# Attention over 39 feature tokens: fp32 tokens kept once, and products on four 64x64 pieces of the array

## What was changed

Tokens stay in one fp32 tensor `x`, and the fp32r parts of tokens and weights, the block-diagonal copy and the masks are gone. Each product works on a 64x64 piece of the array, (a, b) being row half a and column half b. Samples lie on halves a, then b, then a xor b as they pass from tokens to scores, values and mixing. Attention weights have 103 rows (two blocks of 39 tokens at partitions 0 and 64) and are transposed with a matrix that packs them; one plain copy takes the result. Maxima and subtraction are one instruction each for a chunk, not two. Layers share one pair of PSUM banks for the sum (`ps_y`), values and the last layer's worth share `ps_val`, and tokens and turned weights share `ps_t`. The gathers stay as they were. Core of the diff:

```diff
+HALF = P // 2
+QROWS = HALF + F
+HALVES = (slice(0, HALF), slice(HALF, P))
+PIECES = ((0, 0), (1, 1), (0, 1), (1, 0))
+def tokens_at(k):
+    return slice(HALF * k, HALF * k + F)
...
-        x_hi = [sb(f"x_hi{n}", [P, G, TOK], F32R) for n in range(L)]
-        x_lo = [sb(f"x_lo{n}", [P, G, TOK], F32R) for n in range(L)]
-        x_diag = [sb(f"x_diag{n}", [P, G, J, T, F]) for n in range(L)]
-        mix = [sb(f"mix{n}", [TOK, G * H, J, T, F]) for n in range(L - 1)]
+        x = [sb(f"x{n}", [P, 2, 2, TOK]) for n in range(L)]
+        vals = [sb(f"vals{n}", [QROWS, 2, J, H, E]) for n in range(L - 1)]
+        probs = [sb(f"probs{n}", [QROWS, BLOCKS, 2, HALF]) for n in range(L)]
+        turned = [sb(f"turned{n}", [QROWS, J, H, 2, F]) for n in range(L - 1)]
...
-                def by_parts(out, w_parts, x_parts, stop=True):
-                    for k, (w, x) in enumerate(((0, 0), (0, 1), (1, 0))):
-                        last = nc.tensor.matmul(out, w_parts[w], x_parts[x], start=(k == 0), stop=(stop and k == 2), skip_group_check=True)
...
                 def project_keys(n, c):
+                    for h in range(H):
+                        for half in HALVES:
+                            last = nc.tensor.matmul(ps_key[half, 0, h * 2 * TOK:(h + 1) * 2 * TOK], key_w[half, n, h, :],
+                                                    x[n][half, c % 2].rearrange("p b x -> p (b x)"),
...
                 def score(n, c):
-                    for g in range(groups_in(c)):
-                        for j in range(J):
-                            k = (g * J + j) * H * F
-                            last = nc.tensor.matmul(ps_s[0:QROWS, k:k + H * F], x_diag[n][:, g, j, :, :].rearrange("p t q -> p (t q)"),
-                                                    keys[n][:, g, j, :, :].rearrange("p h k -> p (h k)"),
+                    for j in range(J):
+                        for a, b in PIECES:
+                            last = nc.tensor.matmul(ps_s[tokens_at(b), a ^ b, j * H * F:(j + 1) * H * F],
+                                                    x[n][HALVES[a], c % 2, b, j * F:(j + 1) * F],
+                                                    keys[n][HALVES[a], b, j, :, :].rearrange("p h k -> p (h k)"),
...
+                def project_values(n, c):
+                    for j in range(J):
+                        for a, b in PIECES:
+                            last = nc.tensor.matmul(ps_val[tokens_at(a ^ b), b, j * H * E:(j + 1) * H * E],
+                                                    x[n][HALVES[a], c % 2, b, j * F:(j + 1) * F],
+                                                    val_w[HALVES[a], n, :, :].rearrange("p h e -> p (h e)"),
...
+                def project_worth(c):
+                    for h in range(H):
+                        for a, b in PIECES:
+                            to = ps_val[tokens_at(b), a ^ b, 0:J * H * F].rearrange("p (j h k) -> p j h k", j=J, h=H)
+                            last = nc.tensor.matmul(to[:, :, h, :], out_w[HALVES[a], h, :],
+                                                    x[last_l][HALVES[a], c % 2, b, :].rearrange("p (j k) -> p j k", j=J),
...
+                def turn_probs(n, c):
+                    for r in range(BLOCKS):
+                        last = nc.tensor.transpose(ps_t[0:QROWS, 0, r * 2 * F:r * 2 * F + QROWS],
+                                                   probs[n][:, r, :, :].rearrange("p u k -> p (u k)")[:, 0:QROWS], packed[:])
+                def residual(n, c):
+                    for a, b in PIECES:
+                        last = nc.tensor.matmul(ps_y[HALVES[b], a ^ b, 0:TOK], res_w[HALVES[a], n, :], x[n][HALVES[a], c % 2, b, :],
+                                                start=True, stop=False, skip_group_check=True)
+                def mix(n, c):
+                    pe.wait_ge(base_done[n], c + 1)
+                    for j in range(J):
                         for h in range(H):
-                            for t in range(T):
-                                last = nc.tensor.matmul(ps_y[n][E * t:E * (t + 1), g * TOK:(g + 1) * TOK], vals[n][:, g, t, h, :],
-                                                        mix[n][:, g * H + h, :, t, :],
+                            for a, b in PIECES:
+                                u = a ^ b
+                                last = nc.tensor.matmul(ps_y[HALVES[b], u, j * F:(j + 1) * F], vals[n][tokens_at(u), b, j, h, :],
+                                                        turned[n][tokens_at(u), j, h, b, :],
...
-                def spread(n, c, js=range(J)):
-                    for j in js:
-                        last = nc.scalar.activation(mix[n][:, 0:k, j, :, :].rearrange("p n t q -> p n (t q)"), mix_t[:, 0:k, 0:QROWS],
-                                                    ACT.Copy, scale=same[0:TOK, j:j + 1])
+                def take_turned(n, c):
+                    act.wait_ge(t_done[n], c + 1)
+                    copy(turned[n][:].rearrange("p j h b q -> p (j h b q)"), ps_t[0:QROWS, 0, 0:BLOCKS * 2 * F]).then_inc(t_ready[n], 1)
...
-                def low_part(n, c):
...
-                    for g in range(groups_in(c)):
-                        nc.vector.tensor_reduce(top[n][:, g].rearrange("p j h -> p (j h)"),
+                    nc.vector.tensor_reduce(top[n][:], ps_s[0:QROWS, :, 0:BLOCKS * F].rearrange("p u (r k) -> p u r k", k=F),
+                                            AX, ALU.max).then_inc(top_ready[n], 1)
...
+                for a in (halves, pairs, partial, partial_skip, ps_s, ps_val):
+                    nc.vector.memset(a[:], 0.0)
```

More of the change, by code:

```diff
@@ L84, in recsys_attention @@
         mixed_w = sb("mixed_w", [E, H, T, E])
-        out_w = sb("out_w", [P, H, T, F])
+        out_w = sb("out_w", [P, H, F])
         skip_w = sb("skip_w", [P, F])
[L87 to L91, removed]
+        fin_b = sb("fin_b", [ZROWS, 1])
         ident = sb("ident", [P, P])
-        same = sb("same", [P, J])
-        halves = sb("halves", [P, T])
+        packed = sb("packed", [QROWS, QROWS])
+        halves = sb("halves", [P, T, G])
+        pairs = sb("pairs", [QROWS, T])
         cat_sb = sb("cat_sb", [CAT_ROWS, COLS + 1], I32)
@@ L131, in recsys_attention @@
[L131 to L138, removed]
+        x = [sb(f"x{n}", [P, 2, 2, TOK]) for n in range(L)]
+        keys = [sb(f"keys{n}", [P, 2, J, H, F]) for n in range(L)]
@@ new lines, in recsys_attention @@
+        vals = [sb(f"vals{n}", [QROWS, 2, J, H, E]) for n in range(L - 1)]
+        probs = [sb(f"probs{n}", [QROWS, BLOCKS, 2, HALF]) for n in range(L)]
+        top = [sb(f"top{n}", [QROWS, 2, BLOCKS]) for n in range(L)]
+        den = [sb(f"den{n}", [QROWS, BLOCKS, 2]) for n in range(L)]
+        inv = [sb(f"inv{n}", [QROWS, BLOCKS, 2]) for n in range(L)]
+        turned = [sb(f"turned{n}", [QROWS, J, H, 2, F]) for n in range(L - 1)]
+        worth = sb("worth", [QROWS, BLOCKS, 2, F])
+        gain = sb("gain", [QROWS, BLOCKS, 2, F])
@@ new lines, in project_keys, with score @@
+                    last.then_inc(key_done[n], 1)
+                def score(n, c):
+                    for j in range(J):
[3 more added lines that the diff above has]
+                                                    keys[n][HALVES[a], b, j, :, :].rearrange("p h k -> p (h k)"),
+                                                    start=True, stop=True, skip_group_check=True)
+                    last.then_inc(s_done[n], 1)
@@ L425, in score @@
-                def score(n, c):
-                    for g in range(groups_in(c)):
-                        for j in range(J):
-                            k = (g * J + j) * H * F
-                            last = nc.tensor.matmul(ps_s[0:QROWS, k:k + H * F], x_diag[n][:, g, j, :, :].rearrange("p t q -> p (t q)"),
-                                                    keys[n][:, g, j, :, :].rearrange("p h k -> p (h k)"),
-                                                    start=True, stop=True, skip_group_check=True)
-                    last.then_inc(s_done[n], 1)
@@ L483, in _ @@
                 pe.wait_ge(masks_made, 1)
-                pe.wait_ge(rest_idx, 1)
-                turn(0)
+                pe.wait_ge(key_kept, H)
+                turn_tokens(0)
                 pe.wait_ge(fin_loaded, 16 * 2)
@@ L522, in _ @@
                         wait(*keys_taken)
+                        pe.wait_ge(x_ready[1], past1 + 1)
                         project_keys(1, past1)
                         keys_taken = (key_ready[1], past1 + 1)
+                    if past2 is not None:
+                        wait(*y_taken)
+                        residual(1, past2)
                     if this is not None:
-                        pe.wait_ge(parts_made, VALS_MADE)
                         wait(*values_taken)
@@ L565, in _ @@
                         values_taken = (val_ready[1], past1 + 1)
-                        wait(diag_ready[2], past1)
-                        skip_into(1, past1)
```

(53 more changed lines are left out.)

406 lines of the change are left out of this document (136 added, 270 removed).

## The program it belongs to

```python
B, NUM_NUM, NUM_CAT, VOCAB = (2048, 13, 26, 1250)
E, L, H = (64, 3, 2)
F = NUM_NUM + NUM_CAT          # 39 tokens a sample
D = E // H
def _interact(x, wq, wk, wv, wo, wres):
    b, f, e = x.shape
    Q = (x @ wq.T).reshape(b, f, H, D)
    K = (x @ wk.T).reshape(b, f, H, D)
    V = (x @ wv.T).reshape(b, f, H, D)
    scores = jnp.einsum('bqhd,bkhd->bhqk', Q, K) / jnp.sqrt(jnp.float32(D))
    attn = jax.nn.softmax(scores, axis=-1)
    out = jnp.einsum('bhqk,bkhd->bqhd', attn, V).reshape(b, f, e)
    return out @ wo.T + x @ wres.T
num_emb = num_features[:, :, None] * W_num[None] + b_num[None]
cat_emb = cat_tables[jnp.arange(NUM_CAT), cat_features]
x = jnp.concatenate([num_emb, cat_emb], axis=1)
for l in range(L):
    x = _interact(x, W_Q[l], W_K[l], W_V[l], W_O[l], W_Res[l])
flat = x.reshape(x.shape[0], -1)
logits = flat @ W_final.T + b_final
return jax.nn.sigmoid(logits.squeeze(-1))
```

## The kernel as it stood

| | before |
|---|---|
| time, median of 3 runs | 272.33 us (271.56 to 273.1) |
| profiled execution: time, span | 271.56 us, 269.7 us |
| TensorE busy | 249.4 us (92%), 2657 records |
| TensorE weight loads busy | 233.6 us (87%) |
| VectorE busy | 220.1 us (82%), 626 instructions |
| ScalarE busy | 225.1 us (83%), 556 instructions |
| GpSimd busy | 135.8 us (50%), 172 instructions |
| chain that ended last: TensorE | 83% |

### Profiler output for the unedited kernel

The page is one execution under the profiler, slowest core; times in us unless marked ns, Lnnn a source line. Parts: engine busy times, 40 slices in busy tenths (PEclk is TensorE's granted clock), DMA queues, the critical chain, the costliest instruction groups (busy, mean ns, idle before and its releaser), DMA issues.

```text
span 269.7 us, 7158 instructions; the slowest of 8 cores (268.5 to 269.7 us)
## 1 busy us (share of the span) xinstructions
PE 249.4 (92%) x2657; PEld 233.6 (87%) x2657; DVE 220.1 (82%) x626; ACT 225.1 (83%) x556; POOL 135.8 (50%) x172
## 2 busy tenths in 40 slices
PE   3677999999999999999999999999999999999951
PEld 3566889999999999999999999999999999998841
DVE  6634477888998898898988988998899889898772
ACT  1224589999999999999999999999999999999850
POOL 6788712084473663743835736538447364112220
PEclk9999999999999999999999999999999999999995
DMA  3000100000000000000000000000000000000000
GB/s 72 15 13 17 22 5 6 4 8 6 14 8 8 14 5 10 11 7 11 8 8 14 5 10 12 6 10 9 9 14 8 6 14 0 4 0 4 0 2 0
DMA packets 3012, 2.71 MB, mean 10 GB/s; under 512 B 1850, under 2 KB 1992, under 8 KB 2978
## 3 DMA queue, kind: packets, MB, share of 16 engines
q0 software_dynamic: 2112, 1.77, 3.4%
q10 hardware_dynamic: 249, 0.20, 0.5%
q1 hardware_dynamic: 617, 0.28, 0.4%
HBM read 2.24 MB, written 0.00 MB: 8 GB/s over the span
## 4 chain that ended last, share of the span: by engine, by line
PE 83%; DVE 5%; ACT 4%; POOL 3%; issue 2%; DMA 1%; POOLq 0%; DVEq 0%
PE ps_s L430 20%; PE ps_y L445 15%; PE ps_val L380 10%; PE ps_t L421 8%; PE ps_y L380 6%; PE ps_key L398 6%; PE ps_key L402 5%; PE ps_key L399 5%; PE ps_worth L380 5%; ACT mix L673 2%; DMA key_in<-in_w_key 1%; DVE den L748 1%; ACT probs L681 1%; DVE probs L759 1%; POOL tok_main L237 1%
## 5 line engine op out<-in xcount | busy, mean ns | idle before, releaser
L297 POOL TENSOR_TENSOR gain<-probs,worth 78x468 f32<-78x468 f32 (+1 forms) x22 | 30.3, 1378 | 99.7 <-ACT worth L601 99.7
L430 PE MATMUL ps_s<-keys,x_diag 128*78 128x78 f32 x774 | 66.8, 236 | 2.3 <-issue 1.7
L673 ACT ACTIVATE mix<-ps_t,same 117x312 f32<-117x312 f32 (+1 forms) x132 | 60.4, 513 | 7.4 <-PE ps_t L421 5.8
L430 PEld LDWEIGHTS ps_s<-keys,x_diag 128*78 128x78 f32 x774 | 62.4, 153 | 3.5 <-issue 2.7
L766 DVE TENSOR_REDUCE top<-ps_s 78x6 f32<-78x234 f32 x129 | 45.5, 392 | 17.5 <-PE ps_s L430 16.3
L237 POOL DMA_INDIRECT tok_main<-in_tables,row_main x44 | 45.2, 1028 | 10.3 <-issue 8.4
L748 DVE TENSOR_REDUCE den<-probs 78x12 f32<-78x468 f32 (+1 forms) x66 | 41.0, 623 | 9.6 <-ACT probs L681 7.2
L681 ACT ACTIVATE probs<-probs 78x468 f32<-78x468 f32 (+1 forms) x66 | 38.4, 584 | 12.3 <-DVE probs L773 11.8
L445 PE MATMUL ps_y<-mix,vals 117*64 117x117 f32 x688 | 45.0, 272 | 1.2 <-ACT mix L673 1.0
L773 DVE TENSOR_TENSOR probs<-ps_s,top 78x234 f32<-78x234 f32 x129 | 45.0, 388 | 0.1
L398 PE MATMUL ps_key<-x_hi,key_hi 128*128 128x234 f32 (+1 forms) x132 | 42.0, 318 | 0.5 <-ACT x_hi L601 0.5
(11 more groups left out here) (119 smaller groups left out, 517.7 us busy)
## 6 DMA issues: line engine op xcount, KB each, us to landing
tok_main<-in_tables,row_main POOLq DMA_INDIRECT x44
tok_rest<-in_tables,row_rest POOLq DMA_INDIRECT x22
key_in<-in_w_key ACTq DMA_DIRECT2D x1, 144.0 KB, 3.3
val_in<-in_w_val SPq DMA_DIRECT2D x1, 144.0 KB, 3.3
res_w<-in_wres_t SPq DMA_DIRECT2D x2, 32.0 KB, 2.7
num_in<-in_num ACTq DMA_DIRECT2D x1, 52.4 KB
fin_in<-in_w_fin SPq DMA_DIRECT2D x1, 41.8 KB
cat_sb<-in_cat SPq DMA_DIRECT2D x1, 27.1 KB
```

What stands on the lines that cost most here:

```text
L430: last = nc.tensor.matmul(ps_s[0:QROWS, k:k + H * F], x_diag[n][:, g, j, :, :].rearrange("p t q -> p (t q)"), keys[n][:, g, j, :, :].rearr ...
L673: last = nc.scalar.activation(mix[n][:, 0:k, j, :, :].rearrange("p n t q -> p n (t q)"), mix_t[:, 0:k, 0:QROWS], ACT.Copy, scale=same[0:TO ...
```

## On the chip

Run time went up by 5.7%.

The changed kernel takes 287.65 us, median of 4 runs (286.91 to 288.32), beside 271.94 us for the kernel before, median of 4 runs (271.46 to 273.1): a ratio of 1.057 with the interval 1.0524 to 1.0617. It is 5.7% slower, 36.6 us above the 251 us that were predicted. The profiled execution took 288.32 us, its span is 286.6 us.

A forecast was written before the change was run, and what follows sets the result against it. TensorE was taken to bound the loop, with VectorE close behind: 22 steps of 9.5 us, plus 35 us start and tail, 3 start work and 2 from span to time, gave 249, said as 251 us; range 230 to 305 us.

The forecast's parts named there:

- the sum for one step of the loop: TensorE's products, transposes, tokens, gaps and weight loads in one loop step: 9.0 us, taken as 9.5 us with hand-offs.
- The chance of 0.32 for slower: Probability given to the changed kernel being slower, beside 0.63 for faster and 0.05 for the same.
- a high price of each small TensorE instruction: About 290 small TensorE records a step instead of 121; break-even 37 ns a record, closest row 59 ns; slower 0.32.
- row halves that don't overlap: TensorE's products: only column halves of the array overlap, step about 13.4 us, time 332 us; slower 0.32.
- the forecast's own 40 us: Time outside the 22 steps: 35 us start and tail, 3 more start work, 2 from span to time.
- forecast 2.4: Key products on TensorE, a step: 2808 fp32 columns on two pieces at 1.7 ns, 2.4 us.
- forecast 4.1: Scores, values, worth, residual and mixing on TensorE, a step: 9624 fp32 columns on four pieces, 4.1 us.
- 0.5 for weight loads: Imperfect overlap of weight loads on TensorE, a step: 0.5 us, called a guess.
- forecast 1.0: Wider transposes on TensorE, a step: 1.0 us.
- 0.7 for gaps: TensorE's gaps in a step, taken to stay as in the kernel before: 0.7 us.
- 0.5 for hand-offs: Hand-offs between TensorE, VectorE and ScalarE, now nearly equal, raising the step from 9.0 to 9.5 us.

## Afterwards

### Why the prediction was wrong

- **Predicted: 251 us, faster, with the slowest core bound by a 9.5 us step. Measured: 287.65 us beside 271.94, ratio 1.057.** The step that failed is the sum for one step of the loop: it priced TensorE's products, gaps and hand-offs and put nothing for what the gathers do to TensorE, as if their cost didn't depend on what they meet. The main cause of the slowdown is this: a gather (an indirect DMA) issued by GpSimd while TensorE runs a dense stretch of short instructions holds TensorE up, and its completions, until 1.3 to 1.66 us after the issue, on the cores of one die. Two of three gathers there meet such a stretch. A step is then 11.19 us instead of 9.98, and the die's cores end at 282 to 287 us instead of 262 to 266. The time is that of the slowest core. Before, TensorE began 8 to 11 weight loads and matmuls in the half microsecond ahead of a gather, and no completion was late; in the changed kernel it began 32 to 65 ahead of the gathers that did harm.
- **The range, 230 to 305 us, held the result by luck.** The chance of 0.32 for slower rested on two things, a high price of each small TensorE instruction and row halves that don't overlap. On the undisturbed die neither came: its step of 9.98 us for about 290 matmul records is 34 ns a record, under the 37 ns at which the change would have gained nothing.
- **What shows it.** With the gathers of all but the first four chunks left out, and every instruction of TensorE, VectorE and ScalarE kept, both dies ended near 263 us and the kernel took 266.96 us beside 271.86, ratio 0.9824 (0.9746 to 0.9903). Repeated on one chip with the changed kernel: 267.82 beside 286.78 us. With nothing changed but a burst of 192 short TensorE instructions added to the kernel before where a gather is issued, its dies came apart by 16.3 us (321.7 and 305.4). On the long die a burst with a gather in it took 2.17 to 2.26 us on average and one without 1.38 to 1.41; on the short die 1.44 to 1.48 and the same 1.38 to 1.42. The same burst where no gather is issued left all cores within 1.5 us of each other.
- **The simplest explanation, TensorE's instructions alone, fell, by number and by density.** By number: with the gathers left out all of them are still there, and there is no gap. By density: the burst away from the gathers, at 7.2 ns an instruction, made none, and the same products in an order with neighbours on two pieces, not four, made the stream thinner and the undisturbed die 14 us slower, and the gap stayed at 22.7 us. Fewer instructions do help through the meeting: with mixing in BF16, 96 fewer a step, the gap was 4 us and the kernel took 270.41 us beside 272.01 (0.9916 to 0.9967), though late completions were nearly as many.
- **"The clock" is not it:** both dies had the same mean granted clock (0.983 and 0.986) with 22 us between them. Nor are instruction fetches: 51 instead of 22 on their queue, 1.0 to 1.1 us each, alike on both dies. The Trainium skill, "Runtime: NRT & Kernel Launch", section "Instruction fetch mechanics", says that instructions are fetched in blocks of 16 KiB, 256 instructions, and that the cost is mostly hidden; the trace agrees on the block: 0.84 MB in 51 packets, 16 KB each.
- **The rival that was written down (row halves of the array don't overlap, a step of 13.4 us, 332 us) fell.** (22 steps of 13.4 us and the forecast's own 40 us beside them are 335 us, not 332, and its own terms for 251 us add up to 249.) Twelve fp32 score products of 78 columns on four pieces take 0.41 us; 936 columns at 1.7 ns, a quarter of them, are 0.40. Neighbours start 7 ns apart. The Trainium skill, "TensorE: Matmul & The Clock Gate", Part 3, says that tiles on different row and column groups run at once and start about 4 ns apart; the trace agrees on the overlap and shows 7 ns. Putting neighbours on two pieces in place of four cost 14 us on the undisturbed die, 0.6 us a step and not the 3.9 between 13.4 and 9.5; as that order removes only a part of the overlap, it is a lower bound for what the overlap is worth.
- **The terms for TensorE were right except for mixing and transposes.** Of the undisturbed core 5, a step by distances of starts (121 to 132 us of its timeline, shown below): keys 2.5 us (forecast 2.4); scores, values, worth, residual and mixing 5.2 (forecast 4.1, with 0.5 for weight loads beside it); transposes 0.72 + 0.69 (forecast 1.0); tokens 0.40 (0.3); the wait ahead of the keys 0.44 (0.7 for gaps, 0.5 for hand-offs). Mixing is the mis-sized one: 24 products, 48 pairs of load and matmul, take 0.83 us a layer and not 0.40. At 39 columns the columns no longer set the price: a pair costs 17 ns, as much as with the scores' 78 columns (0.41 us for 24 pairs).

```profile
121.22 0.62 PE L369 MATMUL ps_s<-keys,x 64*39 64x78 f32 x24
122.15 1.01 PE L360 MATMUL ps_key<-x,key_w 64*64 64x234 f32 x8 [0.31 <-ACT x L585]
123.09 0.79 PE L399 MATMUL ps_t<-packed,probs 103*103 103x103 f32 x6
123.81 0.86 PE L379 MATMUL ps_val<-val_w,x 64*39 64x128 f32 x24
124.49 0.38 PE L406 MATMUL ps_y<-x,res_w 64*64 64x117 f32 x8
124.69 0.59 PE L369 MATMUL ps_s<-keys,x 64*39 64x78 f32 x24
125.10 0.75 PE L360 MATMUL ps_key<-x,key_w 64*64 64x234 f32 x5
...
125.89 0.86 PE L418 MATMUL ps_y<-turned,vals 39*64 39x39 f32 x44
126.72 0.76 PE L399 MATMUL ps_t<-packed,probs 103*103 103x103 f32 x6
127.41 0.61 PE L390 MATMUL ps_val<-x,out_w 64*39 64x117 f32 x16
...
132.13 1.01 PE L360 MATMUL ps_key<-x,key_w 64*64 64x234 f32 x8 [0.24 <-ACT x L585]
```

- **The bound on the undisturbed die is a ring of hand-offs, not TensorE.** The step there is 9.98 us (122.15 to 132.13) and not 9.5. But halving the mixing instructions left the step at 9.98: TensorE then waited 14.2 us for VectorE's normalized weights where it had waited 4.9, and 9.1 us ahead of the scores, behind ScalarE's copy of the keys, where it had waited 1.8. A step of 9.98 us in place of 9.5 would have brought the sum from 251 to about 262 us (22 x 0.48 = 10.6), still on the side of faster.
- **What stays open.** Which path a gather and TensorE's completions share, and why only one die of a chip suffers. It is the die whose cores hold fewer records of semaphore changes, as one die does in every profile here, the kernel before included (2364 to 2399 a core beside 2835 to 2838). Every execution was recorded, so it isn't shown that the gap would be as large without the recording. The Trainium skill, "NOTIFIC — the notification-queue block", section 7.1, says that the internal pipeline of the block that writes execution records holds its producers back rather than lose a record; no run here shows whether that block takes part. Without gathers, and on the short die, up to 5 pauses of 0.4 to 1.4 us inside a group of products are left on a core in 140 us, where the kernel before has none; their cause is open. Moving the gathers into thin stretches of TensorE, which the cause suggests, wasn't tried.

### To carry to other kernels

When a change cuts products into many small ones, count not only TensorE's columns but what other engines issue beside the dense stretches: here gathers in the wrong half microsecond cost one die 22 us, more than the 7 us that the change gave the other (262 us beside 269). Read the spans of all cores before any line of the slowest: one die 22 us longer at the same clock says that the program's own order, alike on all cores, can't be the whole cause, and the undisturbed die shows what the change itself is worth. And price a small product by what a pair of load and matmul took in the closest row (here 14 to 18 ns), not by its columns alone.

### What the runs showed of the hardware that was not expected

- A gather issued by GpSimd during a dense stretch holds TensorE's completions up to 1.66 us from its issue, on one die: two semaphores, of matmuls 0.45 us apart, changed 0.05 us apart. ScalarE's and VectorE's were on time. On the other die the same meeting cost next to nothing (a burst of 1.44 to 1.48 us with a gather in it, 1.38 to 1.42 without).
- Four 64x64 pieces ran 192 load and matmul instructions in 1.38 us, 7.2 ns each, for products of 39 columns; in the mixing of the changed kernel 96 took 0.83 us, 8.6 ns each.
- TensorE can stay at its slower level for a whole run while the granted clock is recorded as 1.000: with all products in BF16 the same fp32 transposes started 0.174 us apart instead of 0.091. The distance of starts of a shape that both kernels have tells it.
